# Packing the edge slots of four tiles into three gathers, with a rewritten attention stage in a two-layer graph network

## What was changed

The slots of a tile become 96. Of the 128 partitions of a gather, 96 hold the slots of one of the first three tiles of a unit, and the remaining 32 hold a third of the slots of the fourth; so three gathers serve four tiles. The row sums take three matmuls over 96 partitions and three accumulated ones over 32. The indexing runs 12 rounds and writes its results in the new layout; the message stage's one-hot has 12 columns of lanes per group in place of 16. In the embedding only the buffer of transposed h grows, from 2 to the batch length.

The attention stage is rewritten. The destination's h is picked by a matmul ahead of We1 (with h as the weights), so the values' product and its copy go; what is summed and turned is the negative change h - aggr, with Wg folded to match; h is transposed in a step of its own; the self-loops' weights are computed once ahead of the loop; reciprocal square roots are made for four units together by twelve small GpSimd operations in place of one power per unit; and most buffers and lags differ.

Cut to its core:

```diff
+def sum_slots(pe, out, hot, rows):
+    for t in range(CHUNKS):
+        pe.matmul(out[:, t * D:(t + 1) * D], hot[0:REGION, t, :], rows[0:REGION, t, :], start=True, stop=True)
+    for c in range(CHUNKS):
+        last = pe.matmul(out[:, CHUNKS * D:(CHUNKS + 1) * D], hot[REGION:P, c, :], rows[REGION:P, c, :], start=(c == 0), stop=(c == CHUNKS - 1),
+                         tile_position=(REGION, 0))
+    return last
...
-SLOTS = P
+REGION, CHUNKS = 96, 3
+SLOTS = REGION
+SPARE = P - REGION
+WIDE = CHUNKS * P
...
                 def copy_slots(s):
                     if late(s, RING):
-                        dve.wait_ge(rows_loaded[s.slot], s.lap * 16 * TILES)
-                    dve.tensor_copy(slot_src[:, s.slot, :], k["slot_src"][:, bass.ds(s.u * TILES, TILES)]).then_inc(slots_ready, 1)
+                        dve.wait_ge(rows_loaded[s.slot], s.lap * 16 * CHUNKS)
+                    dve.tensor_copy(slot_src[:, s.slot, :], k["slot_src"][:, bass.ds(s.u * CHUNKS, CHUNKS)]).then_inc(slots_ready, 1)
...
-                    for t in range(TILES):
+                    for t in range(CHUNKS):
...
-                    for t in range(TILES):
-                        last = pe.matmul(sum_ps[:, b, t * P:(t + 1) * P], hot[:, b, t, :], rows[:, s.slot, t, :], start=True, stop=True)
-                    last.then_inc(sums_ready, 1)
+                    sum_slots(pe, sum_ps[:, b], hot[:, b], rows[:, s.slot]).then_inc(sums_ready, 1)
...
                 def root(j):
-                    b = j.slot % 4
-                    pool.wait_ge(own, (j.u + 1) * SMALLS)
-                    pool.tensor_tensor(small[:, b, 4, :], small[:, b, 3, :], k["power"][:], ALU.pow).then_inc(rooted, 1)
+                    c = j.slot // BATCH
+                    value, product, estimate = small[:, c, 1], guess[:, c, 0], guess[:, c, 1]
+                    pool.wait_ge(guessed, batch(j) + 1)
+                    done = batch(j) * NEWTON
+                    for _ in range(3):
+                        pool.sem_inc(passed, 1)
+                        pool.tensor_tensor(product, value, estimate, ALU.mult).then_inc(newton, 1)
+                        pool.wait_ge(newton, done + 1)
+                        pool.sem_inc(passed, 1)
+                        pool.tensor_tensor(product, product, estimate, ALU.mult).then_inc(newton, 1)
+                        pool.wait_ge(newton, done + 2)
+                        pool.sem_inc(passed, 1)
+                        pool.tensor_scalar(product, product, -0.5, 1.5, ALU.mult, ALU.add).then_inc(newton, 1)
+                        pool.wait_ge(newton, done + 3)
+                        pool.sem_inc(passed, 1)
+                        pool.tensor_tensor(estimate, estimate, product, ALU.mult).then_inc(newton, 1)
+                        done = done + 4
+                        pool.wait_ge(newton, done)
...
+                def turn_edges(s):
+                    b = s.slot % 2
+                    pe.wait_ge(rows_loaded[s.slot], (s.lap + 1) * 16 * CHUNKS)
+                    if late(s, 1):
+                        pe.wait_ge(edges_ready, s.u)
+                    for c in range(CHUNKS):
+                        pe.transpose(edge_ps[:, 0, c * P:(c + 1) * P], rows[:, s.slot, c, :], k["ident"][:])
                     pe.wait_ge(h_loaded[s.slot], (s.lap + 1) * 16)
-                    if late(s, 4):
-                        pe.wait_ge(sT_ready, s.u - 3)
+                    pe.wait_ge(pick_ready, s.u + 1)
+                    for t in range(CHUNKS):
+                        pe.matmul(edge_ps[:, 1, t * P:t * P + REGION], h_in[:, s.slot, t, :], pick[:, b, t * P:t * P + REGION], start=True, stop=True)
+                    spare = lambda ap: ap.rearrange("p (c s) -> p c s", c=CHUNKS)[:, :, REGION:P]
+                    pe.matmul(spare(edge_ps[:, 1, 0:WIDE]), h_in[:, s.slot, CHUNKS, :], spare(pick[:, b]), start=True, stop=True).then_inc(edges_turned, 1)
+                def pairs(s):
+                    b = s.slot % 2
+                    pe.wait_ge(edges_ready, s.u + 1)
+                    if late(s, 1):
+                        pe.wait_ge(hidden_ready, s.u)
+                    pe.matmul(pre[:, 0:WIDE], k["We1"][:, 0, :], edge_in[:, b, 0], start=True, stop=False)
+                    pe.matmul(pre[:, 0:WIDE], k["We1"][:, 1, :], edge_in[:, b, 1], start=False, stop=True).then_inc(pre_product, 1)
...
+                def sum_rows(s):
+                    b = s.slot % 2
+                    pe.wait_ge(weighted_ready, s.u + 1)
+                    if late(s, 1):
+                        pe.wait_ge(change_own, s.u * TILES)
+                    last = sum_slots(pe, sum_ps, weighted[:, b], rows[:, s.slot])
+                    last.then_inc(sum_product, 1)
+                def turn_h(s):
+                    pe.wait_ge(h_loaded[s.slot], (s.lap + 1) * 16)
+                    if late(s, 2):
+                        pe.wait_ge(changeT_ready, s.u - 1)
+                    elif late(s, 1):
+                        pe.wait_ge(hT_ready, s.u)
                     for t in range(TILES):
+                        last = pe.transpose(h_or_change[:, t * P:(t + 1) * P], h_in[:, s.slot, t, :], k["ident"][:])
                     last.then_inc(h_turned, 1)
...
+                def turn_change(s):
+                    pe.wait_ge(change_own, (s.u + 1) * TILES)
+                    pe.wait_ge(hT_ready, up_to(s.u + 2))
                     if late(s, 1):
+                        pe.wait_ge(changeT_ready, s.u)
                     for t in range(TILES):
+                        last = pe.transpose(h_or_change[:, t * P:(t + 1) * P], change[:, s.slot % BATCH, t, :], k["ident"][:])
+                    last.then_inc(change_turned, 1)
...
+                def gates(s):
                     b = s.slot % 2
                     pe.wait_ge(hT_ready, s.u + 1)
                     if late(s, 1):
-                        pe.wait_ge(value_ready, s.u)
-                    for t in range(TILES):
-                        last = pe.matmul(value_ps[:, t * P:(t + 1) * P], hT[:, s.slot, t * P:(t + 1) * P], k["We1"][:, 1, :], start=True, stop=True)
-                    last.then_inc(value_product, 1)
-                def sum_rows(s):
-                    b = s.slot % 2
-                    pe.wait_ge(weighted_ready, s.u + 1)
-                    if late(s, 1):
-                        pe.wait_ge(sums_own, s.u * SUM)
-                    for t in range(TILES):
-                        last = pe.matmul(sum_ps[:, t * P:(t + 1) * P], weighted[:, b, t, :], rows[:, s.slot, t, :], start=True, stop=True)
-                    last.then_inc(sum_product, 1)
+                        pe.wait_ge(g_ready, s.u)
+                    pe.matmul(g_ps[:], Wg_sum[:], hT[:, s.slot], start=True, stop=False)
+                    pe.wait_ge(changeT_ready, s.u + 1)
+                    pe.matmul(g_ps[:], Wg_less[:], changeT[:, b], start=False, stop=True).then_inc(g_product, 1)
...
-                        (2, dot), (0, turn_in), (4, gates), (0, values), (3, turn_sums), (2, sum_rows),
-                        (0, pairs), (4, turn_gate)]), RING)
+                        (3, dot), (1, turn_edges), (5, gates), (4, turn_change), (2, turn_h), (3, sum_rows), (1, pairs), (5, turn_gate)]), RING)
...
+                def copy_edges(s):
+                    b = s.slot % 2
+                    act.wait_ge(edges_turned, s.u + 1)
+                    if late(s, 2):
+                        act.wait_ge(pre_product, s.u - 1)
+                    act.activation(edge_in[:, b], edge_ps[:, :, 0:WIDE], ACT.Copy).then_inc(edges_ready, 1)
...
+                def copy_change(s):
+                    b = s.slot % 2
+                    act.wait_ge(change_turned, s.u + 1)
                     if late(s, 2):
                         act.wait_ge(g_product, s.u - 1)
-                    act.activation(sT[:, b], h_or_sums[:], ACT.Copy).then_inc(sT_ready, 1)
+                    act.activation(changeT[:, b], h_or_change[:], ACT.Copy).then_inc(changeT_ready, 1)
...
-                        (2, weigh), (0, copy_in), (LAG_NORM + 2, lambda s: apply1(s, 0)), (4, squash),
-                        (0, copy_values), (LAG_NORM + 2, lambda s: apply1(s, 1)), (3, copy_sums),
-                        (LAG_OUT, lambda s: apply2(s, 0)), (0, rectify),
-                        (LAG_OUT, lambda s: apply2(s, 1))]), RING)
+                        (3, weigh), (1, copy_edges), (12, lambda s: apply1(s, 0)), (5, squash), (12, lambda s: apply1(s, 1)),
+                        (4, copy_change), (2, copy_h), (21, lambda s: apply2(s, 0)), (1, rectify), (21, lambda s: apply2(s, 1))]), RING)
...
-                    dve.tensor_scalar(pick[:, b], rel_in[:, s.slot], k["trash"][:], None, ALU.is_equal).then_inc(pick_ready, 1)
+                    dve.tensor_tensor(pick[:, b], rel_in[:, s.slot % BATCH], k["trash"][:].to_broadcast([P, WIDE]), ALU.is_equal).then_inc(pick_ready, 1)
...
```

(151 more changed lines are left out.)

256 lines of the change are left out of this document (140 added, 116 removed).

## The computation

```python
# layer 0: graph convolution
xl  = layer_norm(x)
agg = segment_sum((xl @ gcn_w)[src] * norm[:, None], dst)
out = leaky_relu(batch_norm(agg + gcn_b + xl @ rs_w + rs_b))
x   = layernorm(x + out)
# layer 1: attention over edges
h   = relu(ln(x @ W1 + b1))
ef  = concatenate([h[src], h[dst]], axis=1)
w   = sigmoid(relu(ef @ We1 + be1) @ We2 + be2)[:, 0]
aggr = segment_sum(w[:, None] * h[src], dst)
gate = sigmoid(concatenate([h, aggr]) @ Wg + bg)
x   = layernorm(x + ln(gate * aggr + (1 - gate) * h))
```

## Where the time went without the edit

| what | value |
|---|---|
| median of 3 runs | 4384.12 us (4377.45 to 4393.21) |
| the profiled execution | 4378.03 us, span 4376.2 us |
| busy over the span | TensorE 3288.1 us, VectorE 3518.5 us, ScalarE 2652.2 us, GpSimd 3128.4 us |
| 2700 to 4300 us, in the attention (1600 us) | TensorE 1559.48 us, VectorE 1530.18 us, ScalarE 1289.30 us, GpSimd 1361.26 us |
| eight-largest selection in the indexing | MAX8 45.6 us, replacement 51.8 us, its value load 9.0 us |
| one-hot of the message stage, 26 of 49 groups | 59.0 us on VectorE, 2270 ns each |

### Profiler output for the unedited kernel

The page is one execution under the profiler, slowest core; times in us unless marked ns, Lnnn a source line. Parts: engine busy times, 40 slices in busy tenths (PEclk is TensorE's granted clock), DMA queues, the critical chain, the costliest instruction groups (busy, mean ns, idle before and its releaser), DMA issues. The chain is left out here.

```text
span 4376.2 us, 94368 instructions
## 1 busy us (share of the span) xinstructions
PE 3288.1 (75%) x21975; PEld 2569.0 (59%) x21975; DVE 3518.5 (80%) x11524; ACT 2652.2 (61%) x5590; POOL 3128.4 (71%) x2992
## 2 busy tenths in 40 slices
PE   0000004777777777599999998999999999999995
PEld 0000003444444454488888886877777777777774
DVE  3977874666666655788888883999999999999998
ACT  0026563333333333488888885788788888887887
POOL 3014446777777777477777775888888888888885
PEclk9999999999999999799999999999999999999998
DMA  1037773444444434566666663444444444444442
GB/s 56 0 123 265 259 260 115 120 123 120 121 122 122 122 120 119 175 238 237 238 236 236 237 228 120 124 142 148 138 143 142 145 142 144 146 143 139 140 144 94
DMA packets 390260, 676.92 MB, mean 155 GB/s; under 512 B 71780, under 2 KB 74316, under 8 KB 389952
## 3 DMA queue, kind: packets, MB, share of 16 engines
q1 hardware_dynamic: 338768, 621.16, 43.3%
q0 software_dynamic: 51296, 53.89, 5.2%
HBM read 468.49 MB, written 257.30 MB: 166 GB/s over the span
## 5 line engine op out<-in xcount | busy, mean ns | idle before, releaser
L1046 POOL DMA_INDIRECT conv_rows<-messages,conv_slot_src x784 | 822.1, 1049 | 255.1 <-issue 212.4
L1714 POOL DMA_INDIRECT att_rows<-h,att_slot_src x784 | 819.3, 1045 | 248.4 <-issue 182.0
L1107 ACT ACTIVATE conv_o_out<-conv_o_ps,k_conv_b 128x512 f32<-128x512 f32 x196 | 134.7, 687 | 685.4 <-PE conv_o_ps L1074 685.4
L1083 PE MATMUL conv_sum_ps<-conv_rows,conv_hot 128*128 128x128 f32 x1568 | 233.4, 295 | 306.1 <-issue 208.5
L772 POOL TENSOR_SCALAR msg_y_out<-msg_x_in,msg_inverse,msg_offset 128x128 f32<-128x128 f32 x196 | 187.9, 972 | 375.3 <-DVE msg_offset L734 375.3
L1878 ACT ACTIVATE att_n1n<-att_n,att_small 128x128 f32<-128x128 f32 x784 | 342.2, 485 | 150.0 <-POOL att_scaled L1728 127.0
L1083 PEld LDWEIGHTS conv_sum_ps<-conv_rows,conv_hot 128*128 128x128 f32 x1568 | 200.2, 200 | 343.0 <-issue 337.9
L1721 POOL TENSOR_TENSOR att_small<-att_small,c_power 128x8 f32<-128x8 f32 x201 | 340.4, 1694 | 31.5 <-DVE att_small L185 26.8
L1890 ACT ACTIVATE att_out_sb<-att_n,att_small 128x128 f32<-128x128 f32 x784 | 339.2, 485 | 2.2 <-DVE att_small L189 2.2
L1362 POOL TENSOR_SCALAR emb_x_out<-emb_mixed,emb_small 128x128 f32<-128x128 f32 x392 | 220.6, 571 | 134.5 <-DVE emb_small L1326 134.5
L1371 POOL TENSOR_TENSOR emb_x_biased<-emb_x_out,k_bt_row 128x512 f32<-128x512 f32 x196 | 248.9, 1270 | 79.2 <-DVE emb_x_out L1335 77.8
(11 more groups left out here) (203 smaller groups left out, 11125.1 us busy)
## 6 DMA issues: line engine op xcount, KB each, us to landing
msg_x_in<-in_x SPq DMA_DIRECT2D x49, 1024.0 KB, 7.0
messages<-msg_y_out SPq DMA_DIRECT2D x49, 1024.0 KB, 5.2
conv_y_in<-messages SPq DMA_DIRECT2D x196, 256.0 KB, 3.3
outT<-conv_o_out SPq DMA_DIRECT2D x196, 256.0 KB
emb_x_in<-in_x SPq DMA_DIRECT2D x196, 256.0 KB, 2.7
emb_o_in<-outT SPq DMA_DIRECT2D x196, 256.0 KB, 2.9
x<-emb_x_biased SPq DMA_DIRECT2D x196, 256.0 KB, 2.2
h<-emb_h_out SPq DMA_DIRECT2D x196, 256.0 KB, 2.1
```

Source lines behind the costliest of these rows:

```text
L1046: pool.indirect_dma_start(out=rows[:, s.slot, t, :], out_offset=None, in_=y, in_offset=bass.IndirectOffsetOnAxis(ap=slot_src[:, s.slot, t: ...
L1083: last = pe.matmul(sum_ps[:, b, t * P:(t + 1) * P], hot[:, b, t, :], rows[:, s.slot, t, :], start=True, stop=True)
L1714: pool.indirect_dma_start(out=rows[:, s.slot, t, :], out_offset=None, in_=h, in_offset=bass.IndirectOffsetOnAxis(ap=slot_src[:, s.slot, t: ...
```

## A guess before measuring

TensorE was to pace the convolution, and its work plus a wait for ScalarE the attention. Indexing -26, convolution -175, attention +190 and messages -10 give -21 us; with 15 us more from overlap, 4350 us, range 4120 to 4480.

## Measured

The edit cost 7.7% of the run time.

The changed kernel takes 4724.5 us (median of 4 runs, 4719.28 to 4726.28) against 4384.61 us before: 1.0772 times the time before, 95% interval 1.0751 to 1.0794. The profiled execution has a span of 4724.5 us. The time is 340 us above the one before and outside the range of the prediction.

A forecast was written before the change was run, and what follows sets the result against it.

The forecast's parts named there:

- the ring: Attention: TensorE's transposes of h wait for ScalarE's copy of the change, behind sigmoid and two normalisations; 1.75 us a unit.
- The step that failed: Attention: a unit takes about 7.4 + 1.75 = 9.15 us, nearly 1 us more, 190 us lost.
- the rival: Attention, from the follow-ups: new matmul forms (96 and 32 partitions, 96 columns), not idleness, lower the clock; no chance given.
- the 7.4 us: Attention: TensorE's work in a unit after the change, with values and one product out, wider sums in.
- six pieces of 0.24 us: Row sums on TensorE: six pieces in place of four, of which two passes take about 0.24 us.
- The 15 us: Row sums: 15 us more of gain from partial overlap, as 96 and 32 partitions are disjoint.
- The 4.1 us of TensorE's work in a unit before: Convolution: TensorE's issue a unit before the change, expected near 4.6 us after it with the longer row sums.
- The 10 us for the message stage: Message stage: a gain of 10 us from the shorter one-hot.
- The strongest way to a slower kernel: Attention: the ring also catches the wide edge copy; a unit takes 9.7 us, the kernel about 4450 us.
- The way to a faster kernel: Attention: the wait is hidden; a unit takes 7.6 us, the kernel near 4080 us.

## Afterwards

### Why the prediction was wrong

I forecast 4350 us and probably faster; the kernel took 4724.5 us. What made it slower is the attention stage, by 560 us, and the cause is one ordering: TensorE transposes h directly behind the transposes of the change into the same PSUM tile, and so stands idle until ScalarE, after a sigmoid and two normalisations, has copied the change out. With h's transposes moved to the end of the unit, and ScalarE's copy of them to the end of its list, and nothing else changed, the kernel took 4209.1 us: 515 us less, and 4% faster than the kernel before the change.

- This chain of waits from the gates' product through ScalarE back to TensorE (the ring, below) was foreseen, with its path and its size: 1.75 us of idle TensorE in a unit forecast, 1.87 us measured (9.76 us a unit at full clock less the 7.89 us that TensorE's pieces fill; the profile marks 1.68 us of it as idle).
- **The step that failed: a unit's time was forecast with TensorE at its full clock, 9.15 us.** The wait has a second price. TensorE's granted clock in the stage fell from 1.00 to 0.86, in stretches of some 10 us at 1.2 GHz that begin 1 to 2 us behind a wait, and the mean unit took 11.16 us. Of the 2.0 us by which that is over the forecast, 1.4 us are the clock's and 0.6 us are missing at full clock. With eight useless 128x128 matmuls (16 passes in the trace) put into the wait, which left the unit at 9.76 us, the clock was 1.00 and the stage 281 us shorter, so half of the stage's loss of 560 us is the clock's. The new forms of matmul, which were the rival, stayed in that kernel.
- TensorE's own work in a unit was forecast as 7.4 us and is 7.89 us; over 196 units that is about 100 us. The prediction does not split the 7.4 us, so which piece was too low is not known in full. Picking the destination's h by a matmul, which its list of what goes and comes leaves out, takes 0.87 us from its first start to the next product. The row sums were priced at six pieces of 0.24 us, 1.44 us, and take 1.62 us: 0.76 us from the first of the 96-partition passes to the first of the 32-partition ones, and 0.86 us from there to the next product, where four full matmuls took 0.99 us before. Six passes at the 0.107 us of the transposes would be 0.64 us, so each half is 0.12 to 0.22 us longer. The Trainium skill ("TensorEngine Tiling (Array Packing)", "Key Properties") says that changing the tiling mode drains TensorE; the steps of 0.20 us and more from one start to the next at both changes of form, where passes of one form are 0.11 us apart, fit that. But the step behind the first 32-partition pass is as long, and no run here isolates a cause. The 15 us that disjoint partitions might give by overlap did not come: the passes start one after the other.
- The convolution was forecast to gain 175 us and gained 209 us: 4.31 us a unit in place of 5.39, where I had said 4.6. That TensorE would take over the pace holds: it is busy for 300.00 of 300 us in the middle of the stage, GpSimd for 226. The 4.1 us of TensorE's work in a unit before was too high, as its pieces in the timeline add up to 3.6 us; the longer row sums took back a part of that error.
- The indexing was forecast to gain 26 us and gained 27 us, by 84 in place of 112 selections. The 10 us for the message stage did not come: it took 385.9 us against 383.2 us.
- The strongest way to a slower kernel was given as 9.7 us a unit and 4450 us, with ScalarE's wide edge copy in the ring. At full clock the unit was indeed 9.76 us, but the copy was not on it: in the unit of 3505.82 to 3515.58 us it ends at 3512.65 us, and the normalisation behind it 0.1 us before the sigmoid starts. TensorE's larger work made up that time, and the clock added 1.4 us more.
- The way to a faster kernel, with the wait hidden and 7.6 us a unit, was given as near 4080 us. Its own terms give less: 4384.6 less 26, 175 and 10 us, less 196 times 0.59 us, is about 4058 us. This slip moved only the lower side of the range.
- GpSimd's chain of twelve small operations is not the cause. With four of them the changed kernel still took 4702.9 us, 22 us less. With h's transposes moved as well, the eight that were left out were worth 114 us: 4209.1 against 4094.9 us. The ring had hidden them.

Packing thus gave 236 us in indexing and convolution, and the rewritten attention lost 560 us by two flaws, of which the order of h's transposes is by far the larger. With that order changed and the small operations cut to four, it runs at 7.97 us a unit against 8.28 before. The cut makes the roots coarser, so this measures what the chain costs and is not yet a kernel to use; with the roots as they were, the stage runs at 8.52 us a unit.

### What to carry to other kernels

When two producers share one PSUM tile, look at what stands between them in the order of the writing engine, and follow the consumer's own order through to its copy: here a move by three entries in TensorE's list, with the copy moved to match, was worth 515 us. Price a wait of TensorE twice, as the wait and as what it does to the granted clock in the work behind it; filling it with useless matmuls is a quick test of which of the two one is paying. And when a ring is opened, look for the chain that it hid.

### What the runs showed that I had not expected

- With an idle stretch of 1.7 to 1.8 us in each unit of 9.8 us, the clock fell in about every third or fourth unit; with 0.9 us in each 9.0 us the mean clock was 0.97 (one run), and with the wait filled or nearly gone 1.00. Taking 0.76 us out of the wait was worth 1.93 us a unit.
- Eight extra matmuls a unit made the kernel 281 us faster (4724.5 to 4443.9 us).
